# Reordering x1's stores, two weight pieces, the last gather and the final normalisation of a fused attention and expert kernel

## The edit

Five orders are changed; no arithmetic is.

- SyncE stores `x1acc` and `x1bf` of groups 0 and 1 as before, then `x1bf` of groups 2 and 3, and only then `x1acc` of groups 2 and 3.
- Weight pieces 4 and 5 are requested behind the first gathers instead of ahead of group 3's normalisation. The later first requests wait for one group's store at a time.
- The scatter of expert 6 stands at k = 11 of expert 6's requests (ahead of the request for piece 121) instead of ahead of that for piece 126.
- The gathers of the last expert's rows stand at k = 13 (ahead of piece 123) instead of behind all requests.
- VectorE takes the statistics of eight `x2` chunks ahead of its wait for `xsel`, and the statistics of four more and the shifts of twelve ahead of the last expert's first half; the last four chunks go between the outputs of its second half.

```diff
-            for g in range(NG):
+            def store_x1(g):
                 sync.wait_ge(s_norm, 4 * (g + 1))
                 sync.dma_start(
                     out=x1acc[512 * g:512 * (g + 1), :].rearrange("(c p) d -> p c d", p=128),
                     in_=xn[g]).then_inc(s_x1st[g], 16)
+
+            def store_x1b(g):
                 sync.wait_ge(s_nb, 4 * (g + 1))
                 sync.dma_start(
                     out=x1bf[512 * g:512 * (g + 1), :].rearrange("(c p) d -> p c d", p=128),
                     in_=x1b[g]).then_inc(s_x1b, 16)
 
-            sync.wait_ge(s_gsc, 16 * NS * (E - 1))
+            for g in range(2):
+                store_x1(g)
+                store_x1b(g)
+            for g in range(2, NG):
+                store_x1b(g)
+            for g in range(2, NG):
+                store_x1(g)
+
             sync.wait_ge(s_xsel, 16 * NS)
...
+            def last_rows():
+                gpsimd.wait_ge(s_ext, NS * E)
+                gpsimd.wait_ge(s_gsc, 16 * NS * (E - 1))
+                for sN in range(NS):
+                    gpsimd.indirect_dma_start(
+                        xsel[sN // 2][:, sN % 2, :], None,
+                        x1acc, IOA(idx2[(E - 1) % 2][:, sN:sN + 1], 0),
+                    ).then_inc(s_xsel, 16)
...
             gpsimd.wait_ge(s_del, 4 * NG)
-            wload(4)
-            wload(5)
             norm(3)
             gpsimd.wait_ge(s_x1b, 16 * NG)
             gathers(0)
-            wload(6)
-            wload(7)
-            for g in range(NG):
+            for gi in range(4, 8):
+                wload(gi)
+            for g in range(1, NG):
                 gpsimd.wait_ge(s_x1st[g], 16)
-            for gi in range(8, RING):
-                wload(gi)
+                wload(6 + 2 * g)
+                wload(7 + 2 * g)
             for gi in range(RING, E * NPC):
                 e, k = divmod(gi - RING, NPC)
-                if k == 0 and e > 0:
+                if k == 0 and 0 < e < E - 1:
                     scatter_adds(e - 1)
+                if k == 11 and e == E - 2:
+                    scatter_adds(e)
+                if k == 13 and e == E - 2:
+                    last_rows()
                 wload(gi)
...
-            gpsimd.wait_ge(s_ext, NS * E)
-            gpsimd.wait_ge(s_gsc, 16 * NS * (E - 1))
-            for sN in range(NS):
-                gpsimd.indirect_dma_start(
-                    xsel[sN // 2][:, sN % 2, :], None,
-                    x1acc, IOA(idx2[(E - 1) % 2][:, sN:sN + 1], 0),
-                ).then_inc(s_xsel, 16)
...
             b2_copy(E - 1)
+
+            def fin_var(i):
+                sN = S_ORDER[1][i]
+                last_half(1, i)
+                vector.bn_aggr(fin_mv[:, sN, :], fin_st[:, sN, :]).then_inc(s_fvar, 1)
+
+            for c in range(8):
+                stats2(c)
             vector.wait_ge(s_xsel, 16 * NS)
...
             vector.wait_ge(s_b2v, NS * E)
+            for c in range(12):
+                if c + 8 < 12:
+                    stats2(c + 8)
+                shift_of(c)
             for i in range(NS):
                 last_half(0, i)
-            def fin_var(i):
-                sN = S_ORDER[1][i]
-                last_half(1, i)
-                vector.bn_aggr(fin_mv[:, sN, :], fin_st[:, sN, :]).then_inc(s_fvar, 1)
-
-            stats2(0)
-            for c in range(NCH):
-                if c + 1 < NCH:
-                    stats2(c + 1)
+            for c in range(12, NCH):
+                stats2(c)
                 shift_of(c)
-                if c in (10, 13):
-                    fin_var((c - 10) // 3)
+                if c % 2 == 1:
+                    fin_var((c - 13) // 2)
```

## What the kernel has to compute

```
x  = L0_attn_x                                  # (8, 2048, 1024) f32
Q, K = elu(x @ Wq.T) + 1, elu(x @ Wk.T) + 1     # 64 columns
num, den = causal linear attention of Q, K, V = x @ Wv.T
x  = layernorm(x + (num / (den + 1e-6)) @ Wo.T)         # called x1 in the kernel
Sm = softmax(x @ Wg.T) over 8 experts
G, I = top_k(Sm of each expert, 512)            # each expert picks 512 of the 2048 rows
for each expert e:
    h = gelu_tanh(x[I[e]] @ W1[e] + b1[e])      # 1024 -> 4096
    y[I[e]] += G[e] * (h @ W2[e] + b2[e])       # 4096 -> 1024
out = layernorm(x + y)
```

## The kernel as it stood

| | before |
|---|---|
| time, median of 3 | 1110.93 us |
| profiled execution, its time | 1111.54 us |
| its span (core 3, the slowest) | 1108.7 us |
| spans of the 8 cores | 1088.3 to 1108.7 us |
| TensorE busy | 985.5 us, 89% |
| mean DMA rate over the span | 190 GB/s |

### Its profile

How to read it: one execution, slowest core, us unless ns; L and a number is a source line. 1 busy time by engine, 2 the same in 40 slices (tenths; PEclk the granted TensorE clock), 3 DMA queues, 4 the chain that set the end, 5 groups by cost and what they waited for, 6 DMA issues and landing times.

```text
span 1108.7 us, 13225 instructions; the slowest of 8 cores (1088.3 to 1108.7 us)
## 1 busy us (share of the span) xinstructions
PE 985.5 (89%) x4999; PEld 452.4 (41%) x4999; DVE 250.5 (23%) x679; ACT 278.1 (25%) x419; POOL 210.2 (19%) x244
## 2 busy tenths in 40 slices
PE   3883149998999999999999999999999999999991
PEld 1341024444444444444444444444444444444440
DVE  2577745210110020112011201120112011100283
ACT  1343023301330123013311231023201320133074
POOL 0256120200320030303020302030202102120101
PEclk9685559999999999999999999999999999999995
DMA  9989979999999999999999999999999999999596
GB/s 267 329 182 235 293 172 170 172 186 178 160 173 185 173 169 163 186 172 174 165 187 171 171 160 176 183 174 162 178 184 173 156 176 188 169 158 159 178 345 246
DMA packets 39389, 210.54 MB, mean 190 GB/s; under 512 B 4448, under 2 KB 4960, under 8 KB 22304
## 3 DMA queue, kind: packets, MB, share of 16 engines
q0 software_dynamic: 26432, 161.51, 84.8%
q1 hardware_dynamic: 12464, 47.92, 12.9%
q10 hardware_dynamic: 432, 0.27, 0.1%
HBM read 306.17 MB, written 37.75 MB: 310 GB/s over the span
## 4 chain that ended last, share of the span: by engine, by line
PE 62%; DMA 14%; another core or an unknown queue 8%; DVE 6%; issue 4%; SPq 2%; POOL 2%; ACT 1%; DVEq 0%; POOLq 0%; ACTq 0%
PE bank L759 32%; PE bank L782 25%; DMA exg<-x1bf,idx 10%; DMA cf_s<-cf 2%; DMA x1bf<-exT 2%; PE bank L698 1%; SPq L376 1%; DMA exT<-x1acc,idx 1%; DVE half_st L1129 1%; PE bank L510 1%; POOL exg L412 1%; DVE half_st L1130 1%; PE bank L516 1%; DVE ring L882 1%
## 5 line engine op out<-in xcount | busy, mean ns | idle before, releaser
L759 PE MATMUL bank<-exT,ring 128*128 128x512 bf16 x2048 | 449.2, 380 | 1.9 <-ACT exT L1282 1.6
L782 PE MATMUL bank<-ring,big 128*128 128x512 bf16 x1920 | 421.3, 380 | 0.0
L759 PEld LDWEIGHTS bank<-exT,ring 128*128 128x128 bf16 x2048 | 198.3, 98 | 241.8 <-issue 7.9
L782 PEld LDWEIGHTS bank<-ring,big 128*128 128x128 bf16 x1920 | 187.2, 98 | 221.0 <-issue 1.6
L1293 ACT ACTIVATE big<-bank,b1f 128x512 bf16<-128x512 f32 x256 | 175.8, 687 | 314.7 <-PE bank L759 314.7
L404 POOL DMA_DIRECT2D ring<-w x128 | 73.7, 592 | 518.4 <-PE bank L782 340.5
L1282 ACT ACTIVATE exT<-bank 128x1024 bf16<-128x1024 bf16 x32 | 32.6, 1024 | 388.9 <-PE bank L698 388.9
L1123 DVE SCALAR_TENSOR_TENSOR outsb<-bank,G,outsb 128x512 f32<-128x512 f32 x56 | 42.0, 751 | 374.2 <-PE bank L782 374.2
L412 POOL DMA_INDIRECT exg<-x1bf,idx x32 | 34.3, 1072 | 193.9 <-DVE idx L978 155.7
L994 DVE CAST b2bc<-bank 128x512 bf16<-128x512 f32 x16 | 11.1, 691 | 224.4 <-PE bank L706 224.2
L427 POOL DMA_INDIRECT x1acc<-outsb,idx x28 | 52.0, 1857 | 9.7 <-issue 9.4
(11 more groups left out here) (201 smaller groups left out, 381.6 us busy)
## 6 DMA issues: line engine op xcount, KB each, us to landing
ring<-w POOLq DMA_DIRECT2D x128, 1024.0 KB, 43.2
ring<-x1acc SPq DMA_DIRECT2D x16, 512.0 KB, 12.6
out<-ring SPq DMA_DIRECT2D x16, 512.0 KB, 9.2
big<-xT SPq DMA_DIRECT2D x3, 2048.0 KB, 17.1
ring<-x SPq DMA_DIRECT2D x3, 2048.0 KB, 23.7
x1acc<-ring SPq DMA_DIRECT2D x3, 2048.0 KB, 37.1
big<-xT SPq DMA_DIRECT2D x2, 1024.0 KB, 12.7
outsb<-x SPq DMA_DIRECT2D x1, 2048.0 KB, 26.0
```

The lines of the kernel that those rows point to most:

```text
L759: mm = tensor.matmul(bank[kk % 2][:], slot[gi % RING][:, kt, 128 * jj:128 * (jj + 1)], exT2[e % 2][:, kt * KSEL:(kt + 1) * KSEL], start=(k ...
L782: mm = tensor.matmul(PS4[sN][:], h1T(8 * q + f)[:, 128 * sN:128 * (sN + 1)], slot[gi % RING][:, f, :], start=(q == 0 and f == 0), stop=(q ...
```

## Measured

Run time went up by 1.8%.

| | before | after |
|---|---|---|
| time, median of 8 runs | 1111.26 us | 1131.09 us |
| ratio of the times, 95% interval | 1 | 1.0185 (1.0152 to 1.0219) |
| profiled execution, its time | 1111.54 us | 1133.55 us |
| span of its slowest core | 1108.7 us (core 3) | 1131.6 us (core 2) |

The change made the kernel 1.85% slower, some 20 us. Disturbed runs, which take some per cent longer, are left out of the ratios and of the medians that are given for the experiments (the median before in this table still holds two of them). So a time is compared only with the kernel before on the same chip.

What follows compares the result with a forecast made beforehand. TensorE was taken to set the time from about 157 to 1084 us, with DMA engines full beside it and the change acting on both ends; +2 - 16 + 5 = -9 us, forecast 1101 us, between 1089 and 1111.

Steps and rivals of the forecast that it cites:

- 2 us more at the start: Start: expert 0 begins about 10 us earlier, TensorE stalls about 15 us at expert 1's gathers, expert 1 begins 2 us later.
- 16 less at the end: End: without the wait for the last rows TensorE ends near 1078.5, the span near 1092 us, 16 us less.
- 5 more of stall: End: pieces 123 to 127, requested some 40 us later, share DMA engines with chunk reads and stores; 5 us of stall.
- the chunks run beside the last expert: End: chunk work overlaps the last expert once rows come near 1010; part of the 16 us gain.
- the forecast of 13.8: Tail: the span ends 13.8 us after TensorE's end, the time that followed the last output's fetch before.
- sixteen chunks still being worked off behind TensorE's end: Kernel before, tail: VectorE and ScalarE work off sixteen chunks after TensorE's end at 1083.8; last output fetched at 1094.9.
- the strongest way to a slower kernel: End: scatter and last rows as late as before, last pieces 20 us late, about 1118 us; slower by over 2% 0.04.
- the forecast 1010: End: with the scatter ahead of five pieces, the last expert's rows come near 1010 us; they were gathered only at 1029.3.

## Looking back

### Why the prediction was wrong

The forecast was a time of 1101 us, between 1089 and 1111 (its terms, 2 us more at the start, 16 less at the end and 5 more of stall, give 1102 from 1110.9); measured were 1131 us, 1.85% above the kernel before.

- **Main cause.** VectorE did its work in program order, and the change put chunk work of the final normalisation ahead of the last expert's first half (the first 512 of its 1024 output columns), whose accumulators TensorE needs for the second half. TensorE stood 28.95 us there on the slowest core, against 3.79 before. With VectorE's old order alone put back the kernel took 1111.8 us beside 1130.8 us of the whole change on the same chip, and the wait was gone on every core. With the new order alone put into the kernel before, that kernel was slower by a ratio of 1.0182 (1.0143 to 1.0220), as much as with the whole change.
- **The step that failed** is "the chunks run beside the last expert", with a gain of 16 us at the end. It asked when the chunks arrive and when TensorE ends, not what stands ahead of what on VectorE, and so put the cost of the chunk work ahead of the first half at nothing; it was 25 us more of wait. The diff had the answer: the statistics of eight chunks, the rows, the statistics of four more and twelve shifts now stand ahead of the first half.
- **How the wait comes about.** The first half's first output was due at 1052.7 us (from the kernel with the old order put back, whose first half began at the same time to 0.03 us); VectorE came to it at 1082.25. Of these 29.6 us, 6.3 passed until the eight statistics were done (1059.0), 5.0 with the rows (to 1064.1), and 18.2 in the loop of statistics and shifts. The loop goes at some 1.6 us a chunk: for the first four chunks VectorE's own statistics take that long, and from then on each shift waits for ScalarE's root, which stands in ScalarE's order behind the normalisation of the chunk before (1.61 us a chunk).
- **Its length could have been summed from the profile before.** There the chunks already went at 1.6 us each on VectorE and ScalarE, the statistics of one took 1.5 us, and the additions of the rows 4.9 us. Eight statistics, the rows and a loop of twelve chunks are 12 + 5 + 19 = 36 us. From the first chunk at 1026.8, as it came after the change, that is 1063, ten us behind 1052.7 even if no later chunk had come late.
- **What strict order does.** VectorE stood idle for the second, third and fourth chunk for 6.46, 6.00 and 6.03 us, while the last rows, its next work, had been there since 1013.8. The Trainium skill, page "PSUM — Partial Sum Buffer", section "Engine vs sequencer instructions", says that the queues of ScalarE, VectorE and GpSimd are strictly first in, first out; the trace agrees, with these three waits. With 0.90 and 0.32 us for the next two chunks they make 19.7 of the 29.6 us. So slow chunk loads have a part in the wait, but only because the order puts them ahead of the first half: with the new order alone in the kernel before, where the chunks are read when the weights are done, TensorE stood 36.87 us.
- **The gain that was meant is real, and too small.** The tail from TensorE's end to the end of the span fell from 24.9 to 14.2 us, close to the forecast of 13.8. The forecast saw sixteen chunks still being worked off behind TensorE's end; in the profile before, thirteen of them were normalised by then (the fourteenth began on ScalarE at 1083.69 us), so only the last three and the outputs behind them were left to gain from. The new order buys 11 us behind TensorE and pays 25 us of wait ahead of it.
- **The stall from late weights, put at 5 us because the last five pieces are requested some 40 us later, did not come.** TensorE ran the first half in 27.79 us without a gap, and with VectorE's old order put back also the second, though pieces 123 to 127 were requested as late. The outcome named as the strongest way to a slower kernel, scatter and rows as late as before, was the wrong one: the rows landed at 1013.8 us, near the forecast 1010.
- **Why early rows and loads gain nothing without the order.** With VectorE's old order put back the ratio is 1.0003 (0.9986 to 1.0020), with the new start in it. TensorE's short wait is gone, but chunk work starts behind the first half as before (1059.6 us), takes 33 us, and the tail is 26.3 us. Nor was that wait worth its 3.79 us before: it stood at that length on the slowest core alone, and two cores whose spans were 2.2 and 3.2 us shorter had 0.16 us or none.
- **The start was forecast rightly.** The forecast was that expert 0 starts some 10 us earlier, that TensorE then stalls about 15 us for the gathers of expert 1, and that expert 1 begins 2 us later. Expert 0 began some 8 us earlier on the slow cores, and TensorE then stood 11.7 to 15.8 us for those gathers, which lie behind pieces 4 to 20 in the queue of full DMA engines; on the slowest core it went on 2.6 us later than before. Alone, the start gave a ratio of 1.0015 (0.9996 to 1.0033). The slowest core of the changed kernel came 7.2 us later to the last expert's first half than that of the kernel before, and these 7.2 us were there before any change of the end acted. The ratio leaves at most 4 us of this to the start, and what makes the rest is left open. It is not only which core is the slowest, since the mean over the eight cores came some 5 us later too (1016.9 and 1022.3 us).

An order that takes the few chunks that have landed by 1050 us, and then the first half, was not tried.

### What to carry to other kernels

When work is moved ahead on an engine that works in order, sum all that now stands ahead of the next result another engine waits for, each item with its own wait, and compare that with the time at which the result is due. Work that goes in step with a second engine costs the period of the pair (here 1.61 us), not its own instruction (0.16 us). An earlier request helps only if some engine is free to use what it brings, and in a stretch where the DMA engines are full it can move a wait instead of removing it, as here with the first gathers (10 us earlier, and then 15.76 us of wait instead of 3.15).

### What the runs showed of the hardware

Chunk loads beside weight loads were far slower than alone. Beside the weights the first 512 KB chunk reached VectorE 12.9 us after the first request (1013.9 to 1026.8), and the next ones about every 8 us (1034.8, 1042.4, 1050.1). With the weights gone, in the kernel before with VectorE's new order alone, the first was there after 4.3 us (1058.8 to 1063.1) and the second within 1.6 us of it. The windows of the changed kernel's slowest core show full DMA engines until 1058 (busy us of PE, PEld, DVE, ACT, POOL, then TensorE's granted clock, DMA share and GB/s):

```profile
1013.00:1030.00 17.00, 16.95 (x80) 7.69 (x80) 1.50 (x3) 6.85 (x10) 0.00 (x0) 1.00 1.01 195
1030.00:1058.00 28.00, 27.61 (x126) 12.39 (x127) 9.30 (x19) 2.96 (x6) 0.00 (x0) 1.00 1.00 255
1058.00:1086.70 28.70, 0.00 (x0) 0.01 (x1) 16.84 (x37) 16.43 (x31) 0.00 (x0) 0.57 0.74 298
1086.70:1097.00 10.30, 10.23 (x34) 4.03 (x36) 5.44 (x12) 3.26 (x6) 0.00 (x0) 0.71 0.21 81
1097.00:1117.50 20.50, 20.37 (x94) 9.09 (x93) 8.41 (x20) 9.38 (x16) 2.94 (x3) 1.00 0.37 149
```

The Trainium skill, page "DMA: Bandwidth & Descriptors", section "Queues, rings and completion order", says that each DMA engine serves its queues in turn, a packet of descriptors at a time; that weights and chunks advanced together agrees with it, and no run here shows the turns themselves.

A wait of TensorE also costs time behind it. In the 28.7 us in which it stood, its granted clock fell to 0.57 in the mean; in the 10.3 us after that it was 0.71, so partly at the lower of its two levels (1.2 GHz), and then 1.00 (2.4 GHz). The second half took 30.71 us, against 27.79 with VectorE's old order put back, where TensorE had not stopped: 2.9 us more. The kernel before shows the same behind its 3.79 us of wait: the granted clock was 0.82 in the mean of the next 9.6 us, and the second half took 29.47 us.
